# Separate loads for the B and C rows of a state-space scan, and less of the scan's work on GpSimd

### Which function is being tuned?

```
x   = layernorm(x); xn = rmsnorm(x)
x_in, z = split(xn @ in_proj)                      # 256 channels each
x_conv  = silu(causal_conv4(x_in) + conv_b)
dt_low, B, C = split(x_conv @ x_proj)              # 64, 16, 16
dt  = softplus(dt_low @ dt_proj + dt_proj_b)
A   = -exp(A_log)                                  # 256 x 16
for t:  h = h * exp(dt_t * A) + (dt_t * u_t) * B_t # u = x_conv
        y_t = sum over 16 states of h * C_t
y   = (y + x_conv * D) * silu(z);  out = y @ out_proj
```

### What does the change do?

B and C rows are loaded by DMAs of their own, 512 KB each, with their own semaphores: a row of B is refilled when the input term has read it, a row of C when the products have. GpSimd multiplies the second half by C in odd states other than the last of a batch (14 of 32); VectorE does the other 18. VectorE, not GpSimd, normalises chunks 2 and 3, after the convolution of chunks 0 and 1; their transposes on TensorE come behind `x_dbl(1)`, with warm-up matmuls in between. For chunks 2 and 3 ScalarE makes 1+e of the softplus, which VectorE made in L955. ScalarE's decay of the second state of batch 1 comes ahead of its copies of z, and GpSimd's `dt_u(2)`, `dt_u(3)` come at state 4. A dummy Exp comes ahead of the first decay. The loops over rings of four are written out.

```diff
-    ON_POOL = (1, 2, 3)
+    POOL_STATES = tuple(k for k in range(B * NS) if k % RING in (1, 3) and k % NS < NS - 1)
...
-            def load_bc(k):
-                i = k % RING
-
-                sp.wait_ge(s_input_term, k + 1)
-                if i in ON_POOL:
-                    sp.wait_ge(s_states_times_c_on_pool, k // RING * NP + on_pool(i + 1))
-                else:
-                    sp.wait_ge(s_states_times_c, k // RING * ND + on_vector(i + 1))
-                sp.dma_start(BC[:, i, :, :], bc_dram[k // NS, :, k % NS, :].unsqueeze(0).broadcast_to([P, 2, T])
-                             ).then_inc(s_bc_slot_loaded[i], 16)
+            def load_b(k):
+                i = k % RING
+
+                if k >= RING:
+                    sp.wait_ge(s_input_term, k - RING + 1)
+                sp.dma_start(BC[:, i, 0, :], bc_dram[k // NS, 0, k % NS, :].unsqueeze(0).broadcast_to([P, T])
+                             ).then_inc(s_b_slot_loaded[i], 16)
+
+            def load_c(k):
+                i = k % RING
+
+                if k >= RING:
+                    if k - RING in POOL_STATES:
+                        sp.wait_ge(s_states_times_c_on_pool, on_pool(k - RING))
+                    else:
+                        sp.wait_ge(s_states_times_c, on_vector(k - RING))
+                sp.dma_start(BC[:, i, 1, :], bc_dram[k // NS, 1, k % NS, :].unsqueeze(0).broadcast_to([P, T])
+                             ).then_inc(s_c_slot_loaded[i], 16)
...
-            for k in range(RING, B * NS):
+            for k in range(RING, B * NS + RING - 1):
                 if k == NS:
                     sp.wait_ge(s_bc_stored, 16 * NC)
-                load_bc(k)
+                if k < B * NS:
+                    load_b(k)
+                if k - RING + 1 >= RING:
+                    load_c(k - RING + 1)
...
-                if c >= HC:
-                    pool.wait_ge(s_ln1_scales, c + 1)
-                    for j in range(CT):
-                        last = pool.tensor_scalar(xn[:, c, j, :], X[:, c * CT + j, :], mv[:, c, j, 0:1],
-                                                  rs[:, c, j:j + 1], ALU.subtract, ALU.mult)
-                    last.then_inc(s_normed_on_pool, 1)
...
-                if k >= RING - 1 and (k - RING + 1) % RING in ON_POOL:
+                if k - RING + 1 in POOL_STATES:
                     second_half_times_c(k - RING + 1)
...
-                if k == 6:
+                if k == RING:
                     dt_u(2)
-                if k == 8:
                     dt_u(3)
...
+            def log_argument(c):
+                b, hc = divmod(c, HC)
+                act.wait_ge(s_softplus_exp, c + 1)
+                act.activation(tmp1[b][:, hc, :, :], DU[:, b, :, hc * CH:(hc + 1) * CH], ACT.Identity, bias=1.0
+                               ).then_inc(s_log_argument, 1)
...
+            act.activation(warm[:, 1:2], zero[:, 0:1], ACT.Exp)
...
-            for k in range(NS):
-                decay_first(1, k // RING, k % RING)
-                decay_second(1, k // RING, k % RING)
-                if k == 0:
+            for k in range(NS, B * NS):
+                decay_first(k)
+                decay_second(k)
+                if k == NS + 1:
                     take_z(2)
                     take_z(3)
-                else:
-                    first_norm(k - 1)
+                elif k > NS + 1:
+                    first_norm(k - NS - 2)
...
+            normed(2)
+            normed(3)
             dve.wait_ge(s_conv_rows_loaded, 16)
...
                 dve.wait_ge(s_states_first_half, k + 1)
+                dve.wait_ge(s_c_slot_loaded[i], 16 * (k // RING + 1))
...
-            turn_x(2)
             z_product(1)
-            turn_x(3)
+            warm_up(3, 3)
             pe.wait_ge(s_weights_loaded, 16 * NLOADS)
             x_dbl(0)
+            warm_up(2, 3)
             dt(0)
             x_dbl(1)
+            turn_x(2)
+            turn_x(3)
             dt(1)
```

More of the change, by code:

```diff
@@ L49, in sandwich_kernel @@
     RING = 4
-    ON_POOL = (1, 2, 3)
-    NP = len(ON_POOL)
-    ND = RING - NP
+    POOL_STATES = tuple(k for k in range(B * NS) if k % RING in (1, 3) and k % NS < NS - 1)
     XP = 4
@@ L117, in sandwich_kernel @@
         zero = sb("zero", [P, P])
-        warm = sb("table_warmer", [P, 3])
+        warm = sb("table_warmer", [P, 4])
         X = sb("X", [P, NT, DM])
@@ L271, in sandwich_kernel @@
         s_dt_u = sem("dt_u")
-        s_bc_slot_loaded = [sem(f"bc_slot_loaded{i}") for i in range(RING)]
+        s_b_slot_loaded = [sem(f"b_slot_loaded{i}") for i in range(RING)]
+        s_c_slot_loaded = [sem(f"c_slot_loaded{i}") for i in range(RING)]
         s_decay_first_half = sem("decay_first_half")
@@ L337, in sandwich_kernel @@
         s_vector_rows_loaded = sem("vector_rows_loaded")
-        s_normed_on_pool = sem("normed_on_pool")
         s_dt_u_second = sem("dt_u_second")
@@ L341, in sandwich_kernel @@
         s_z_taken = sem("z_taken")
+        s_log_argument = sem("log_argument")
         s_tap_weights = sem("tap_weights")
@@ L364, in sandwich_kernel, with on_pool, on_vector @@
         out_rows = out.rearrange("b (t p) d -> p (b t) d", p=P)
[L366 to L372, removed]
+        def on_pool(k):
+            return sum(j <= k for j in POOL_STATES)
+        def on_vector(k):
+            return k + 1 - on_pool(k)
         block = ctx.enter_context(nc.Block())
@@ L434, in _ @@
             for k in range(RING):
-                load_bc(k)
+                load_b(k)
+                load_c(k)
             store_bc(2)
             store_bc(3)
-            for k in range(RING, B * NS):
+            for k in range(RING, B * NS + RING - 1):
                 if k == NS:
                     sp.wait_ge(s_bc_stored, 16 * NC)
-                load_bc(k)
+                if k < B * NS:
+                    load_b(k)
+                if k - RING + 1 >= RING:
+                    load_c(k - RING + 1)
             for c in range(NC):
@@ L475, in _ @@
         def _(pool):
-            pool.sem_inc(s_input_term, RING)
-            pool.sem_inc(s_states_times_c_on_pool, NP)
             pool.memset(zero[:, :], 0.0)
@@ L533, in second_half_times_c @@
                 i = k % RING
-                pool.wait_ge(s_states, k + 2)
+                pool.wait_ge(s_states, k + 1)
+                pool.wait_ge(s_c_slot_loaded[i], 16 * (k // RING + 1))
                 pool.tensor_tensor(DB[:, i, 1, :], DB[:, i, 1, :], BC[:, i, 1, :], ALU.mult).then_inc(s_states_times_c_on_pool, 1)
@@ L550, in _ @@
                     pool.wait_ge(s_dt_u, 1 + HC)
-                pool.wait_ge(s_bc_slot_loaded[i], 16 * (k // RING + 1))
+                pool.wait_ge(s_b_slot_loaded[i], 16 * (k // RING + 1))
                 if k == 0:
@@ L555, in _ @@
                     continue
-                pool.wait_ge(s_y_summed, k + 1)
+                if k >= RING:
+                    pool.wait_ge(s_y_summed, k - RING + 1)
                 pool.tensor_tensor(DB[:, i, :, :], DU[:, b, :, :],
@@ L561, in _ @@
             for k in range(B * NS - RING + 1, B * NS):
-                if k % RING in ON_POOL:
+                if k in POOL_STATES:
                     second_half_times_c(k)
@@ L696, in logarithm, with decay_first, decay_second @@
                                ).then_inc(s_logarithm, 1)
[L698 to L707, removed]
-                else:
-                    act.wait_ge(s_states, s + (b * NS + i + 1))
-                act.activation(states[1], DT[:, b, 1, :], ACT.Exp, scale=aneg[:, 1, bass.ds(s + i, 1)]
-                               ).then_inc(s_decay_second_half, 1)
+            def decay_first(k):
+                b, s = divmod(k, NS)
+                if k:
+                    act.wait_ge(s_states_times_c_first_half, k)
+                act.activation(states[0], DT[:, b, 0, :], ACT.Exp, scale=aneg[:, 0, s:s + 1]).then_inc(s_decay_first_half, 1)
+            def decay_second(k):
+                b, s = divmod(k, NS)
+                if k:
+                    if k - 1 in POOL_STATES:
+                        act.wait_ge(s_states, k)
+                    else:
+                        act.wait_ge(s_states_times_c, on_vector(k - 1))
+                act.activation(states[1], DT[:, b, 1, :], ACT.Exp, scale=aneg[:, 1, s:s + 1]).then_inc(s_decay_second_half, 1)
+            def log_argument(c):
[3 more added lines that the diff above has]
+                               ).then_inc(s_log_argument, 1)
             def first_norm(t):
@@ L727, in _ @@
             act.wait_ge(s_vector_columns, 1)
-            take_turned_x(2)
             silu_conv(0)
-            take_turned_x(3)
             silu_z(1)
@@ L735, in _ @@
             take_x_dbl(1)
+            take_turned_x(2)
+            take_turned_x(3)
             exponential(0)
@@ L742, in _ @@
             silu_conv(2)
+            act.activation(warm[:, 1:2], zero[:, 0:1], ACT.Exp)
             act.wait_ge(s_a_negated, 1)
```

(113 more changed lines are left out.)

### What does the profiler show before the change?

How to read it: one execution, slowest core, us unless ns; L and a number is a source line. 1 busy time by engine, 2 the same in 40 slices (tenths; PEclk the granted TensorE clock), 3 DMA queues, 4 the chain that set the end, 5 groups by cost and what they waited for, 6 DMA issues and landing times.

```text
span 465.9 us, 3599 instructions
## 1 busy us (share of the span) xinstructions
PE 293.3 (63%) x1007; PEld 150.0 (32%) x1007; DVE 325.6 (70%) x507; ACT 167.1 (36%) x258; POOL 299.4 (64%) x183
## 2 busy tenths in 40 slices
PE   8579950956594778696657567979363316899100
PEld 3223310422241223232223222647153302688100
DVE  5914999997798988269999999457846683022236
ACT  1427686132332231064343435255450000336004
POOL 4990386199998979739998999242810002778824
PEclk9958985899676777599988899999765555699755
DMA  7128632025254354504526331000162000284473
GB/s 197 58 65 216 273 101 78 13 90 180 90 173 153 125 178 166 193 1 171 190 99 203 146 126 58 1 1 1 46 183 48 0 0 12 56 192 63 35 190 90
DMA packets 32697, 49.64 MB, mean 107 GB/s; under 512 B 5062, under 2 KB 22188, under 8 KB 32684
## 3 DMA queue, kind: packets, MB, share of 16 engines
q1 hardware_dynamic: 29260, 45.24, 30.5%
q0 software_dynamic: 3424, 4.26, 5.1%
HBM read 43.92 MB, written 5.57 MB: 106 GB/s over the span
## 4 chain that ended last, share of the span: by engine, by line
POOL 39%; issue 21%; DVE 13%; DMA 9%; PE 8%; POOLq 4%; ACT 3%; DVEq 1%; SPq 0%
POOL DB L558 15%; POOL DB L535 11%; DMA BC<-bc_rows 5%; POOL ffn_sum_rows L607 4%; DMA ffn_sum_rows<-DB,idx 3%; POOL DB L598 2%; PE PS L1513 2%; POOL BC L505 2%; POOLq L576 2%; PE PS L1364 1%; DVE PS L1008 1%; PE PS L1410 1%; DVE DB L1015 1%; POOL DU L528 1%; POOL rs L501 1%
## 5 line engine op out<-in xcount | busy, mean ns | idle before, releaser
L1425 PE MATMUL PS<-DB,ident 128*128 128x512 f32 x256 | 138.7, 697 | 61.3 <-POOL DB L535 60.8
L558 POOL TENSOR_TENSOR DB<-DU,BC 128x2048 f32<-128x2048 f32 x31 | 139.9, 4515 | 28.1 <-PE PS L1425 13.7
L1425 PEld LDWEIGHTS PS<-DB,ident 128*128 128x128 f32 x256 | 55.1, 223 | 143.9 <-POOL DB L535 79.0
L1008 DVE TENSOR_TENSOR_SCAN PS<-PS,DB 128x1024 f32<-128x1024 f32 x32 | 73.2, 2286 | 19.9 <-POOL DB L558 13.0
L701 ACT ACTIVATE PS<-DT,aneg 128x1024 f32<-128x1024 f32 x32 | 35.8, 1118 | 82.5 <-DVE DB L1010 82.5
L535 POOL TENSOR_TENSOR DB<-DB,BC 128x1024 f32<-128x1024 f32 x24 | 56.8, 2367 | 9.1 <-DVE DB L1015 9.1
L1015 DVE TENSOR_TENSOR_SCAN DB<-PS,DB 128x1024 f32<-128x1024 f32 x24 | 54.7, 2279 | 0.0
L710 ACT ACTIVATE PS<-DT,aneg 128x1024 f32<-128x1024 f32 x32 | 35.8, 1117 | 37.7 <-DVE DB L1015 23.7
L598 POOL DMA_INDIRECT DB<-ffn_in_rows,idx x16 | 15.5, 970 | 48.5 <-DVE idx L1252 43.9
L1010 DVE TENSOR_TENSOR DB<-PS,BC 128x1024 f32<-128x1024 f32 x32 | 39.2, 1225 | 1.1
L607 POOL DMA_INDIRECT ffn_sum_rows<-DB,idx x16 | 25.2, 1573 | 5.5 <-issue 3.7
(11 more groups left out here) (204 smaller groups left out, 474.9 us busy)
## 6 DMA issues: line engine op xcount, KB each, us to landing
BC<-bc_rows SPq DMA_DIRECT2D x32, 1024.0 KB, 5.2
DA<-in_L_ffn_W_dram SPq DMA_DIRECT2D x16, 256.0 KB, 3.7
DB<-ffn_sum_rows SPq DMA_DIRECT2D x8, 256.0 KB, 3.9
ffn_sum_rows<-zero POOLq DMA_DIRECT2D x4, 384.0 KB, 4.9
X<-in_L_attn_x_dram SPq DMA_DIRECT2D x4, 256.0 KB, 3.9
ffn_in_rows<-DB SPq DMA_DIRECT2D x4, 256.0 KB, 2.4
out_dram<-DB SPq DMA_DIRECT2D x4, 256.0 KB, 2.5
XA<-in_L_attn_conv_w_dram SPq DMA_DIRECT2D x1, 512.0 KB, 4.8
```

The source lines that it names most:

```text
L558: pool.tensor_tensor(DB[:, i, :, :], DU[:, b, :, :], BC[:, i, 0, :].unsqueeze(1).broadcast_to([P, H, T]), ALU.mult).then_inc(s_input_term, 1)
L1008: dve.tensor_tensor_scan(states[0], states[0], DB[:, i, 0, :], 0.0, ALU.mult, ALU.add).then_inc(s_states_first_half, 1)
L1425: last = pe.matmul(PS[:, 2 * hc + h, :], ident[:, :], DB[:, i, h, hc * CH:(hc + 1) * CH], start=False, stop=False, skip_group_check=True)
```

### How long did it take before?

| | |
|---|---|
| time, median of 3 | 466.97 us (466.2 to 467.17) |
| profiled execution | 467.6 us, span 465.9 us |
| busy: DVE, POOL, PE, ACT | 325.6, 299.4, 293.3, 167.1 us |
| POOL input term L558 | x31, 4515 ns each |
| POOL times C L535 | x24, 2367 ns each |
| DVE scans L1008, L1015, L1017 | 2286, 2279, 2288 ns each |
| DVE times C L1010 | x32, 1225 ns each |
| BC loads | x32, 1024 KB, 5.2 us to landing |
| chain that ended last | POOL 39%, issue 21%, DVE 13%, DMA 9%, PE 8% |

### What happened to the run time?

The kernel now needs 6.2% less time.

The changed kernel takes 437.46 us (436.8 to 438.13) where the kernel before takes 466.59 (465.76 to 467.17) beside it: a ratio of 0.9377, 95% interval 0.9355 to 0.9399, or 29.1 us less. 449 was predicted, 442 to 457. E1 to E4 ran on one chip and E5 and E6 on another.

A forecast was written before the change was run, and what follows sets the result against it. GpSimd and its loads set the pace of the scans before, VectorE after; savings of about 11.5 us in the scans, 4.5 ahead of them and 2 before state 2 made 18, so 449 us, range 442 to 457.

The forecast's parts named there:

- the direction: Whole kernel: faster by over 0.2% at chance 0.95, within 0.2% at 0.02, slower at 0.03.
- the scans: Scan of state 2 to the last gate: 201 us instead of 212.7, about 11.5 us saved.
- the stretch ahead of the first scan: Start to first scan: about 4.5 us saved, from an earlier x_dbl(0) less the cost of later transposes.
- x_dbl(0) to start 6 to 7 us earlier: Ahead of the scans: x_dbl(0), no longer behind transposes waiting for GpSimd until 26.05, starts 6 or 7 us earlier.
- 2 us back for the transposes put later: Ahead of the scans: transposes and their copies, put back later in the same path, return some 2 us.
- the limit: In the scans: VectorE becomes the limit, as four states mostly cost GpSimd 22.8 us instead of 25.2.
- Its work: VectorE, states 2 to 31: 17 x 6.92 + 13 x 5.7, or 191.7 us; gates between batches add 2.4.
- The idle time: VectorE in the scans: 4 us at state 4's input and the batch boundary, 3 us from last product to gate.
- two causes at once: Scans before: GpSimd's work, 25.2 us per four states, plus a DMA wait for a refilled BC slot in most rings.
- States 0 and 1 with the softplus of chunks 2 and 3: VectorE's path before state 2: moving 1+e to ScalarE saves about 2 us.
- 1+e to fill 3 us of VectorE's path: Before state 2: 1+e on ScalarE takes 3 us off VectorE's path and returns some on ScalarE.
- The way in which it could have ended slower: In the scans: TensorE's clock stays at half, 6.8 us of matmuls a state hold back the ring: about 470 us.

The follow-up runs named there:

- E1: The changed kernel without its five new warm-up matmuls (three ahead of x_dbl(0), two behind it): 437.11 us.
- E4: The changed kernel with a row of B loaded only when the products with C of its slot are done; GpSimd keeps 14 products: 437.19 us.
- E5: The changed kernel with rows of B waiting for the products with C again and GpSimd multiplying three states of four by C: 446.98 us.
- E6: The changed kernel with GpSimd normalising chunks 2 and 3, transposes ahead of x_dbl(0), and 26 warm-up matmuls in TensorE's wait: 443.65 us.
- the last two experiments: E5 and E6, both made from the changed kernel: 446.98 and 443.65 us.

### Why was the prediction wrong: the direction and the scans held, TensorE's clock ahead of them was left out?

The kernel became 29.1 us faster (466.59 to 437.46); 18 were forecast. The two largest parts are the stretch ahead of the first scan, which became 11.7 us shorter, and a loop between GpSimd and its own loads in the scans, worth 8.9 us. The step that failed is the stretch ahead of the first scan: the forecast left TensorE's clock out of it.

**Ahead of the first scan: 4.5 us forecast, 11.7 measured.** The forecast took x_dbl(0) to start 6 to 7 us earlier, since it no longer stands behind transposes that wait for GpSimd's normalisation; it started 7.4 earlier (26.95 to 19.54). It gave 2 us back for the transposes put later; behind the second x_dbl the path became 0.9 longer. What it did not count is that the matmuls behind the wait ran at half the clock. In the kernel before TensorE stood idle for 6.3 us, and the granted clock over the next 13 us was 0.53; x_dbl, dt and x_dbl took 3.6, 3.8 and 3.6 us. In the changed kernel they take 1.9 to 2.0, and 5.2 us go. 7.4 + 5.2 - 0.9 makes the 11.7. These durations stood in the trace before: a sum that moves a matmul away from an idle gap has to price it at the other clock.

The cause of the half clock is the gap and not the missing warm-ups. Without the change's five warm-up matmuls the kernel took 437.1 us with the same 1.9 to 2.0 us per group. With the old order put back and the gap filled by 26 matmuls whose result nobody reads, the groups took 1.9 to 2.0 us also in the old order, and the first scan started at 50.8 us, 6.1 later than in the changed kernel: that is the order's part at the full clock, read from one execution of each. The Trainium skill (TensorE: Matmul & The Clock Gate, section "What's actually happening") says that the throttled state is the default and that activity releases it; the rows agree, with 0.53 granted behind the idle stretch and 1.00 behind the filled one. How much the gap costs varies: with the old order put back and nothing in the gap, the profiled execution lost 1.1 us to it (7.5 from x_dbl(0) to the end of x_dbl(1) against 6.4) and not 5.2. There the clock was at half from 22 to 28 us, for the most part while TensorE was idle; in the kernel before it was at half from 25 to 38, while the matmuls ran. So part of the 5.2 us is chance of the profiled execution, and what the gap costs on the average of executions is not settled here.

**The scans: 201 us forecast from state 2 to the last gate, 197.75 measured.** VectorE did become the limit. Its work was forecast as 191.7 us and is 191.3 (197.75 less 2.3 for the gates between the batches and 4.2 of waits). The idle time was too high in the forecast: 4 us ahead of and at the batch boundary and 3 us behind the last product, measured 2.1 and 2.1.

**Why the scans were held before.** The forecast named two causes at once, GpSimd's work and its waits for rows. The runs show that the two made one loop: GpSimd's product with C frees a slot, the joint load of B and C waits for that product, and GpSimd's input term waits for the load. With both parts of the change taken back (rows of B waiting for the products, GpSimd at three products of four) the stretch from state 2 to the last gate took 206.6 us and the kernel 447.0. With the loads alone separated (GpSimd still at three products of four) it took 191.8 us and the kernel 436.1; with the products alone moved (rows of B still waiting for the products) 197.0 and 437.2. Either opens the loop: as the kernel was changed it is worth 8.9 us (206.6 to 197.75), with the loads alone separated 14.8. Beside the separate loads, moving products to VectorE only makes VectorE's stretch longer: it adds 12.0 us of work and takes 6.0 us of idle time away, and the kernel's time shows no gain from it (437.5 against 436.1).

**The other 6.0 us of the scans** remained gained with both taken back, and they lie in two places. 3.5 of them lie ahead of the gate between the batches. GpSimd's two products dt*u for batch 1 stood there inside its rings, 2.4 us each, and VectorE's two longest waits for GpSimd came behind them (2.4 and 2.35 us); made at state 4 they come ahead of a wait for the sums. From the input term of state 4 to that of state 8 GpSimd took 29.6 us before and 26.9 with both taken back, so 2.7 of the 3.5 fit this move. The forecast gave it no term. The other 2.5 lie at the batch boundary and behind it. Before, VectorE waited 6.8 us there for a decay that stood in ScalarE's queue behind the copies of z; with the decay ahead of them it waited 2.1, and with both taken back this wait was gone altogether. But in that run VectorE's waits for GpSimd behind the boundary grew from 1.8 to 4.2 us and the wait at the last gate from 5.1 to 6.8, so most of the 6.8 was lost again to the loop. All this is read from the traces; neither the order at the boundary nor the place of dt*u was put back alone.

**States 0 and 1 with the softplus of chunks 2 and 3: 2 us forecast, 3.3 measured.** VectorE reached the subtraction of the logarithm 18.5 us behind the first scan, before 21.8. The forecast took 1+e to fill 3 us of VectorE's path, and some to come back on ScalarE. In the trace before, the two instructions filled 5.9 us; in the changed kernel VectorE waits 3.2 us in their place for ScalarE's logarithm, and a wait of 0.6 us for ScalarE earlier in the stretch is gone: 5.9 - 3.2 + 0.6 makes the 3.3. In the runs that leave this part as changed the stretch was 25.8 to 27.4 us long, so 1.7 to 3.3 us are its size. No run separated the moved 1+e from the earlier table load.

**The way in which it could have ended slower**, TensorE at half clock holding up the sums in the scans, did not come: between the scan of state 2 and the boundary the granted clock was 0.92, before 0.80.

In all, between the two traces: 11.7 ahead of the scans (6.1 by the order, the rest by the clock), 3.3 in states 0 and 1, 8.9 by opening the loop of product, load and input term, 6.0 by the rest of the scans (the place of dt*u and the order at the boundary, not tested alone), 0.6 behind. That is 30.4 us between the profiled spans, where the medians are 29.1 apart.

### What carries over to other kernels?

When an engine waits for a load that waits for the same engine's own earlier work, look for the whole loop: here giving each row its own refill, or giving one of the products away, opened it, and beside the first the second added nothing. Price matmuls that are moved away from an idle gap at the clock they will have, not the one they had: the longest and shortest duration of the same matmul form in the trace show both. Side work of the engine that sets the pace belongs where that engine waits anyway. And a wait that is removed is worth only what the next limit leaves of it: with the loop still closed, VectorE's 6.8 us behind ScalarE's queue went and 2.5 were gained.

### What did the runs show of the hardware that was not expected?

The penalty behind much the same idle gap differs between executions: behind 6.3 us of idle three matmul groups took 3.62, 3.78 and 3.61 us in the kernel before, and behind 6.1 us they took 2.97, 1.98 and 1.96 with the old order put back into the changed kernel. The granted clock was at half from 25 to 38 us in the first and from 22 to 28 in the second. In the kernel before as a whole, clock and time go together: of eleven executions beside the last two experiments the one with the highest mean granted clock (0.832) took 458.0 us, the one with the lowest (0.791) 468.1. That the changed kernel varies less is not shown: its four executions lay within 436.8 to 438.1, those of the kernel before beside them within 465.8 to 467.2.

VectorE's 1+e over 128x1024 took 0.69 us in each of two instructions while GpSimd was idle, and 3.18 and 2.83 us in the two that ran while GpSimd was at work; either of these ended 0.5 to 0.6 us after an instruction of GpSimd had ended. GpSimd's product beside them took 2.79 us, where the mean is 2.37. The slow two also write another tile, and no run tests the cause.
